# Sandwich transformer layer: projection weights staged as f32 slabs and cast on ScalarE, first norms earlier, 1/std behind a batch's exponentials

### What is the reference?

```python
x = x + LN(attn(LN(x)))       # causal attention with q, k, v, o projections and biases
x = x + LN(ffn(LN(x)))        # relu(x @ Wq1.T + b1) @ Wq2.T + b2
# Wq1, Wq2 ternary: clip(round(W / (mean|W| + 1e-5)), -1, 1)
```

### What does the change do?

Wv, Wk and Wq are loaded as 24 f32 pieces of 512 KB into the four slab buffers that otherwise serve the feed-forward weights, and ScalarE casts each to bf16 (`cast`). The V bias and the slab loads of the feed-forward weights stand behind the first of them. Tiles 2 and 3 of x are loaded once a cast or two are done. The second norm is ahead of the first V result. Fourteen extra matmuls run at the start. K and Q results have six store buffers instead of four; the first loads of cached K, V and of Q come later in SyncE's order; the feed-forward slab sums are spread differently over the opening. In attention a batch's 1/std (in `at_begin`) comes behind its two exponentials; transposes of the attention output (`tro`) are allowed a batch or two later.

```diff
+NW = 24
+NST = 6
     ln1(0)
+    cast(1)
+    ln1(1)
+    cast(3)
     for t in range(4):
-        if t < 3:
-            ln1(t + 1)
         tr(t)
+        if t < 2:
+            ln1(t + 2)
+        if t > 0:
+            cast(1)
         qjob("v", 0, t, 0)
     for t in range(4):
         ln1(4 + t)
+        cast(1)
         qjob("v", 0, t, 1)
...
             qjob("v", 1, tl, half)
+            cast(1)
     for g in range(2):
         for j in range(8):
             qjob("k", g, j)
+            if len(casts) < 24:
+                cast(1)
...
-    for r in range(NB):
-        qs.append(("kvload", r))
...
-    for q in range(3):
-        qs.append(("qload", q))
     qs.append(("bsq", 0))
...
+    for q in range(3):
+        qs.append(("qload", q))
+    for r in range(NB):
+        qs.append(("kvload", r))
...
         if job[0] == "tro":
-            return job[1] < state["otr"]
+            return job[1] < state["otr"] and state["batch"] > state["otr_at"][job[1]] + 1
...
-            at_begin()
             steps += [("qk", n), ("qk", n + 1)]
+            at_begin()
...
-        s_stK = [sb(r1, f"s_stK{i}", [128, 512], BF16) for i in range(4)]
+        s_stK = [sb(r1, f"s_stK{i}", [128, 512], BF16) for i in range(NST)]
...
+                elif t >= 2:
+                    e.wait_ge(a_cast, t - 1)
                 e.dma_start(s_xb[t % 4][:], rows(d_x, t)).then_inc(m_xb[t % 4], 16)
...
-            cast_load(s_wv, d_wvT, m_wv[0], slice(0, 512))
-            for k in range(2):
-                m = e.memset(s_stV[k][:], 1.0)
-            m.then_inc(p_ones, 1)
-            e.wait_ge(m_wv[0], 16)
+            for n in range(4):
+                load_weights(n)
             e.dma_start(s_bv[:], d_bv).then_inc(m_bv, 16)
-            cast_load(s_wv, d_wvT, m_wv[1], slice(512, D))
-            e.wait_ge(m_wv[1], 16)
-            cast_load(s_wk, d_wkT, m_wk)
-            e.wait_ge(m_wk, 16)
-            cast_load(s_wq, d_wqT, m_wq)
...
+                if s[0] == "cast":
+                    e.wait_ge(a_cast, s[1] + 1)
+                    if s[1] + 4 < NW:
+                        load_weights(s[1] + 4)
+                    else:
+                        load_slab(s[1] + 4 - NW)
...
+            for k in range(14):
+                e.matmul(pO[0], s_ident[:], s_stV[0][:, 0:512], start=True, stop=True)
...
+                if s[0] == "cast":
+                    n = s[1]
+                    e.wait_ge(m_g[n % 4], 16 * (n // 4 + 1))
+                    if n < 8:
+                        half, c = n // 4, 2 * (n % 4)
+                        e.activation(s_wv[:].rearrange("p (c d) -> p c d", c=DC)[:, c:c + 2, half * 512:half * 512 + 512],
+                                     s_gbuf[n % 4][:].rearrange("p (c d) -> p c d", c=2), AF.Identity).then_inc(a_cast, 1)
+                    else:
+                        c = n % 8
+                        e.activation((s_wk if n < 16 else s_wq)[:, c * D:(c + 1) * D], s_gbuf[n % 4][:],
+                                     AF.Identity).then_inc(a_cast, 1)
```

More of the change, by code:

```diff
@@ L67, in gamma, with cast @@
             slabs["gamma"] += 1
+    casts = []
+    def cast(n):
+        for _ in range(n):
+            qs.append(("cast", len(casts)))
+            casts.append(0)
     for t in range(4):
@@ L95, in plan @@
             qjob("q", g, j)
-            gamma(1)
+            if j % 2 == 0:
+                gamma(1)
             if g == 1 and j % 2 == 1:
@@ L125, in plan @@
             qs.append(("bmm", 15))
-        if j == 3:
+        if j == 2:
             qs.append(("bound",))
-        if j % 2 == 1:
-            gamma(1)
+        if j == 6:
+            qs.append(("spread",))
+        gamma(1)
     P["qjobs"] = qjobs
@@ L166, in plan @@
         for j in range(8):
-            stream.append(("q", g, j))
             if g == NG - 1:
+                stream.append(("tro", j) if j < 4 else ("tr3", j - 4))
                 if 0 < j < 5:
                     stream += [("wo", j - 1, 0), ("wo", j - 1, 1)]
-                stream.append(("tro", j) if j < 4 else ("tr3", j - 4))
+            stream.append(("q", g, j))
     last_k, last_proj = ("k", NG - 1, 7), ("q", NG - 1, 7)
@@ L181, in plan @@
     steps = P["steps_a"]
-    state = {"mm": 0, "otr": 0, "tro": 0, "ln3": 0, "proj": True, "keys": True, "slab": 0.0, "budget": 0.0}
+    state = {"mm": 0, "otr": 0, "tro": 0, "ln3": 0, "proj": True, "keys": True, "slab": 0.0, "budget": 0.0,
+             "batch": 0, "otr_at": {}}
     def window_ready(w, g, pr):
@@ L235, in fill @@
         state["budget"] = min(state["budget"], 4.0) + rate
+        state["batch"] += 1
         done = []
@@ L279, in loads_for_wo @@
             steps.append(("otr", state["otr"]))
+            state["otr_at"][state["otr"]] = state["batch"]
             state["otr"] += 1
@@ L286, in plan @@
                 steps.append(("ldwo",))
+            steps += [("qk", n), ("qk", n + 1)]
             at_begin()
-            steps += [("qk", n), ("qk", n + 1)]
             if b == 2 * g + 1 and q + 3 < len(pairs):
@@ L498, in build_program @@
         m_const, m_tri, m_bqk = sem("m_const"), sem("m_tri"), sem("m_bqk")
-        m_wv = [sem("m_wv0"), sem("m_wv1")]
-        m_wk, m_wq, m_wo = sem("m_wk"), sem("m_wq"), sem("m_wo")
+        m_wo = sem("m_wo")
         m_bv, m_bo, m_b2 = sem("m_bv"), sem("m_bo"), sem("m_b2")
@@ L504, in build_program @@
         m_g = [sem(f"m_g{i}") for i in range(4)]
-        m_stK = [sem(f"m_stK{i}") for i in range(4)]
+        m_stK = [sem(f"m_stK{i}") for i in range(NST)]
         m_stV = [sem(f"m_stV{i}") for i in range(2)]
@@ L514, in build_program @@
         m_y = [sem("m_y0"), sem("m_y1")]
-        c_ones, p_ones = sem("c_ones"), sem("p_ones")
+        c_ones, a_cast = sem("c_ones"), sem("a_cast")
         a_sq, t_sq, v_bmax, a_brow, v_brow = (sem(n) for n in ("a_sq", "t_sq", "v_bmax", "a_brow", "v_brow"))
@@ L551, in stored_wait @@
                 k = kq_of[job]
-                e.wait_ge(m_stK[k % 4], 16 * (k // 4 + 1))
+                e.wait_ge(m_stK[k % NST], 16 * (k // NST + 1))
         n_kq, n_v = len(kq_of), len(v_of)
@@ L612, in store @@
                     dst = d_kv[j, g, :, 0:512] if job[0] == "k" else d_q[j, g]
-                    e.dma_start(dst, s_stK[k % 4][:]).then_inc(m_stK[k % 4], 16)
+                    e.dma_start(dst, s_stK[k % NST][:]).then_inc(m_stK[k % NST], 16)
             for s in steps_q:
@@ L667, in load_slab, with load_weights @@
                 e.dma_start(s_gbuf[n % 4][:], d_w1[k] if k < 32 else d_w2[k - 32]).then_inc(m_g[n % 4], 16)
-            cast_load(s_wv, d_wvT, m_wv[0], slice(0, 512))
-            for k in range(2):
-                m = e.memset(s_stV[k][:], 1.0)
-            m.then_inc(p_ones, 1)
-            e.wait_ge(m_wv[0], 16)
-            e.dma_start(s_bv[:], d_bv).then_inc(m_bv, 16)
-            cast_load(s_wv, d_wvT, m_wv[1], slice(512, D))
-            e.wait_ge(m_wv[1], 16)
-            cast_load(s_wk, d_wkT, m_wk)
-            e.wait_ge(m_wk, 16)
-            cast_load(s_wq, d_wqT, m_wq)
+            def load_weights(n):
+                dst = s_gbuf[n % 4][:]
+                if n < 8:
+                    half, c = n // 4, 2 * (n % 4)
+                    src = d_wvT[c * 128:(c + 2) * 128, half * 512:(half + 1) * 512].rearrange("(c p) d -> p c d", p=128)
+                    dst = dst.rearrange("p (c d) -> p c d", c=2)
+                else:
+                    c = n % 8
+                    src = (d_wkT if n < 16 else d_wqT)[c * 128:(c + 1) * 128, :]
+                e.dma_start(dst, src).then_inc(m_g[n % 4], 16)
+            for n in range(4):
+                load_weights(n)
+            e.dma_start(s_bv[:], d_bv).then_inc(m_bv, 16)
             e.dma_start(s_brow[0][:], d_bqr).then_inc(m_brow[0], 16)
             e.dma_start(s_brow[1][:], d_bkr).then_inc(m_brow[1], 16)
-            for n in range(4):
-                load_slab(n)
             for s in steps_q:
-                if s[0] == "gamma":
+                if s[0] == "cast":
[4 more added lines that the diff above has]
+                        load_slab(s[1] + 4 - NW)
+                elif s[0] == "gamma":
                     e.wait_ge(v_gam, s[1] + 1)
@@ L738, in proj @@
                     result_wait(e, ("tr", 4 * g + tl))
[L739 to L743, removed]
                 for c in range(k0, k1):
                     cs = slice(c * 128, (c + 1) * 128)
+                    if job[0] == "v" and job[1:3] == (0, 0) and c % 2 == 0:
+                        e.wait_ge(a_cast, 4 * job[3] + c // 2 + 1)
+                    elif job[0] == "k" and job[1:] == (0, 0):
+                        e.wait_ge(a_cast, 8 + c + 1)
+                    elif job[0] == "q" and job[1:] == (0, 0):
+                        e.wait_ge(a_cast, 16 + c + 1)
                     if job[0] == "tr":
@@ L778, in prog_pe @@
                     m.then_inc(t_sq, 1)
-                elif s[0] == "bound":
+                elif s[0] == "spread":
```

(38 more changed lines are left out.)

### Where does the old version spend its time?

The page is one execution under the profiler, slowest core; times in us unless marked ns, Lnnn a source line. Parts: engine busy times, 40 slices in busy tenths (PEclk is TensorE's granted clock), DMA queues, the critical chain, the costliest instruction groups (busy, mean ns, idle before and its releaser), DMA issues.

```text
span 2276.7 us, 49206 instructions; the slowest of 8 cores (2267.0 to 2276.7 us)
## 1 busy us (share of the span) xinstructions
PE 2076.1 (91%) x17700; PEld 1056.8 (46%) x17700; DVE 1008.1 (44%) x1723; ACT 1329.6 (58%) x1613; POOL 150.6 (7%) x272
## 2 busy tenths in 40 slices
PE   4978897899988989899989998999889999999998
PEld 1433443445544544455445554455445544444443
DVE  3465775774235763432343234332433253442603
ACT  0235776778866786677767777777667722112130
POOL 1010020110000110000000000000000000000100
PEclk8989998999998999999999999999999999999999
DMA  8786899766354553322342223322432131221201
GB/s 165 209 279 192 241 280 257 219 196 186 104 153 134 182 181 113 122 83 60 97 145 87 58 82 126 111 65 62 127 128 62 52 104 65 75 93 37 95 17 65
DMA packets 164087, 290.73 MB, mean 128 GB/s; under 512 B 47760, under 2 KB 82576, under 8 KB 163856
## 3 DMA queue, kind: packets, MB, share of 16 engines
q1 hardware_dynamic: 121296, 144.18, 21.6%
q0 software_dynamic: 42560, 143.42, 20.8%
HBM read 229.34 MB, written 67.37 MB: 130 GB/s over the span
## 4 chain that ended last, share of the span: by engine, by line
PE 76%; DVE 8%; issue 7%; ACT 5%; DMA 4%; DVEq 0%; ACTq 0%; SPq 0%; POOL 0%; POOLq 0%
PE pF L874 15%; PE pF L884 11%; PE pS L803 11%; PE pO L823 9%; PE pS L884 6%; PE pF L756 6%; PE pS L874 5%; ACT s_PT L1182 4%; PE pF L750 3%; PE pF L865 3%; PE pS L756 2%; DVE s_st L899 2%; DVE s_st L900 2%; PE pS L865 1%; DMA KV<-s_stK 1%
## 5 line engine op out<-in xcount | busy, mean ns | idle before, releaser
L1182 ACT ACTIVATE s_PT<-pS,s_cneg 128x1024 bf16<-128x1024 f32 (+3 forms) x1152 | 1133.5, 1040 | 313.5 <-PE pS L803 312.5
L803 PE MATMUL pS<-s_q,s_kv 64*128 64x512 bf16 (+3 forms) x2304 | 364.3, 369 | 96.9 <-ACT s_PT L1182 92.6
L823 PEld LDWEIGHTS pO<-s_kv,s_PT 128*128 128x128 bf16 x8448 | 338.2, 98 | 141.2 <-issue 24.8
L874 PE MATMUL pF<-s_ln3T,s_w1q 128*128 128x512 bf16 x1536 | 368.4, 382 | 5.3 <-DVE s_ln3T L1059 4.8
L823 PE MATMUL pO<-s_kv,s_PT 128*128 128x65 bf16 x8448 | 358.5, 194 | 5.4 <-DVE s_PT L996 5.4
L884 PE MATMUL pF<-s_w2q,s_hT 128*128 128x512 fp8e4 x1376 | 332.8, 384 | 8.2 <-DVE s_z L1053 4.0
L1132 ACT ACTIVATE s_rstd<-s_st,s_eps 128x1 f32<-128x1 f32 x128 | 37.6, 294 | 418.3 <-DVE s_st L902 418.3
L1069 DVE TENSOR_SCALAR s_hT<-pF,s_b1T 128x512 bf16<-128x512 f32 x160 | 120.1, 750 | 274.6 <-PE pF L874 273.7
L874 PEld LDWEIGHTS pF<-s_ln3T,s_w1q 128*128 128x128 fp8e4 x1536 | 135.3, 98 | 196.7 <-issue 59.0
L884 PEld LDWEIGHTS pF<-s_w2q,s_hT 128*128 128x128 bf16 x1376 | 122.3, 98 | 175.7 <-issue 57.0
L803 PEld LDWEIGHTS pS<-s_q,s_kv 64*128 64x128 bf16 x2304 | 111.6, 93 | 186.1 <-issue 145.6
(11 more groups left out here) (111 smaller groups left out, 1514.1 us busy)
## 6 DMA issues: line engine op xcount, KB each, us to landing
s_kv<-KV SPq DMA_DIRECT2D x288, 260.0 KB, 2.8
s_gbuf<-w POOLq DMA_DIRECT2D x128, 512.0 KB, 5.4
s_xb<-x SPq DMA_DIRECT2D x32, 512.0 KB, 7.4
s_xr<-x POOLq DMA_DIRECT2D x32, 512.0 KB, 5.4
X<-s_z POOLq DMA_DIRECT2D x32, 512.0 KB, 3.0
s_tb<-X POOLq DMA_DIRECT2D x32, 512.0 KB, 6.0
y<-s_y POOLq DMA_DIRECT2D x32, 512.0 KB, 3.0
KV<-s_stV SPq DMA_DIRECT2D x16, 528.0 KB, 6.0
```

The costliest lines, as they stand in the source:

```text
L803: m = e.matmul(pS[n % 2][:, par * 512 + lo:(par + 1) * 512], kv[ro, (c % 4) * 128:(c % 4 + 1) * 128], s_q[q % 3][ro, lo:512], start=True, ...
L823: m = e.matmul(pO[par][:, t * 128:t * 128 + 65], s_PT[n % 4][:, par * 512 + t * 128:par * 512 + (t + 1) * 128], kv[:, vo:vo + 65], start=( ...
L874: m = e.matmul(bank, s_w1q[:, fc * 1024 + k * 128:fc * 1024 + (k + 1) * 128], s_ln3T[:, k * 512:(k + 1) * 512], start=(k == 0), stop=(k == ...
L1182: e.activation(hv(s_PT[n % 4][:])[:, :, lo:512], hv(pS[n % 2][:])[:, :, lo:512], AF.Exp, bias=s_cneg[:, pr:pr + 1], scale=0.125).then_inc( ...
```

### How fast was the old version?

| what | value |
|---|---|
| time, median of 3 runs | 2284.86 us (2284.65 to 2285.18) |
| profiled execution, its time | 2278.24 us |
| its span, slowest core (all: 2267.0 to 2276.7) | 2276.7 us |
| TensorE matmuls busy | 2076.1 us (91%) |
| ScalarE busy | 1329.6 us (58%) |
| VectorE busy | 1008.1 us (44%) |
| share of the last chain: TensorE, VectorE, issue, ScalarE, DMA | 76%, 8%, 7%, 5%, 4% |

### What was predicted before the run?

TensorE was taken to bound the kernel nearly everywhere; 30 us from the opening (up to the first scores; 22 loads, 8 Q store) and 40 us from attention gave 2215 us, range 2185 to 2250.

### What happened to the run time?

Run time went down by 3.4%.

| | before | after |
|---|---|---|
| time, median of 4 runs | 2285.02 us | 2205.95 us (2205.0 to 2211.11) |
| ratio, 95% interval | | 0.9659 (0.9642 to 0.9675) |
| span of the profiled execution, slowest core | 2276.7 us (core 0) | 2203.4 us (core 5) |
| K results start, mean of the 8 cores | 79.0 us | 73.4 us |
| first scores, mean of the 8 cores | 211.8 us | 192.0 us |

The kernel takes 79 us less, near the forecast of 2215 us. In the means 20 us of it lie in the opening and 57 us in the attention stage; the rest behind the last scores did not move. Times and ratios are of fast executions, in which neither die (cores 0 to 3, 4 to 7) was over 1% longer than the other. Means of cores are worked out from the first and last start of the matmuls in question on each core of the profiled execution, one per kernel.

A forecast was written before the change was run, and what follows sets the result against it.

The forecast's parts named there:

- 1/std behind the exponentials: Attention stage: statistics get two microseconds more, recovering 40 of TensorE's 92.3 us of waits for exponentials; ScalarE has little slack per batch.
- The staged weights: Opening: weight slabs in small pieces, bias no longer ahead, let K results start earlier than 80.6 us, about 22 us gained.
- the loads decide: Opening, after the first V: about 13 MB of x, V and K weights at 225 GB/s take some 58 us.
- The earlier first V result: Opening: the first V result, whose eviction waited for the V bias until 25.8 us, comes at about 14 us.
- The Q phase: Opening, Q store of 19.57 us: six store buffers and later cache loads give back some 8 us.
- The casts on ScalarE: Opening: 24 casts, about 1 us each by the exponentials' size, fit into ScalarE's idle time.
- The way to the other side: Casts delay 1/std, four slab buffers throttle weights, opening loses 20 us, late norms eat attention's gain: 2300 us; slower 0.05.

### Why was the prediction right, and which of its steps was wrong?

The kernel went from 2285 to 2206 us; 2215 was forecast. The main cause is the one that was named: 1/std behind the exponentials gives 47 of the 79 us when it is turned alone. Around it the sum is in part luck. Of its 70 us, 30 were to come from the opening and 40 from attention; measured in the means of the cores were 20 (24 on the four cores whose clock stayed up) and 57. One term was wrong and was made good by gains that the forecast had not counted, one was put down to the wrong part, and one was too small.

- **The main cause, 1/std behind the exponentials (40 us forecast, about 50 measured).** The forecast said that the next exponentials stand behind a 1/std whose statistics are not ready, and that the turn gives back 40 of TensorE's 92.3 us of waits for exponentials. That mechanism is shown from both sides: turned alone in the kernel before it gives 2234.0 us against 2280.7 (47 us), and turned back in the kernel after it takes that away again (2252.2 us; from 0.9659 to 0.9875 of the time before, some 49 us). ScalarE's idle time ahead of 1/std fell from 106.7 to 25.4 us and TensorE's waits for exponentials from 92.3 to 25.7 us, with that one turn. The time from the first to the last scores fell by 49.7 us. The term was sized too small, because it took ScalarE's short slack in a batch for a limit: 66.6 us of these waits went. Not all of it is gain, since VectorE now gets 1/std later (it waits 63.1 us for it, 37.0 before): with the same turn waits for masks rose from 5.4 to 18.3 us and those for banks that VectorE empties from 4.0 to 11.9. The Trainium skill, PSUM — Partial Sum Buffer, section Engine vs sequencer instructions, calls ScalarE's queue strict FIFO; the trace agrees: an exponential whose scores were done by 251.4 us began at 254.00 us, right behind a 1/std that had waited 1.89 us.
- **The staged weights (22 us forecast, none measured, and a net loss).** The step that failed is that "the loads decide" when the K results can start: 13 MB at 225 GB/s by 58 us. K did start some 6 us earlier than before (in the means 73.4 for 79.0 us), but with the weights loaded and converted by the queue as before it starts at 70.6 us, no later. K stands behind the transpose of the eighth tile (64.9 us before, 55.5 after, 57.5 with the old loads, on the profiled cores) and eight V results; from the start of that transpose to K it is 15.5 to 17.9 us. The earlier first V result was forecast rightly (14 us, measured 13.1), but it bought nothing: VectorE then waited 8.2 us for x tiles, and 0.4 us with the old loads. All in all the staged weights, with the x tiles that wait for their casts, made the kernel slower: without them it takes 2196.7 us at 0.9618 of the time before, against 0.9659 with them, some 9 us. Ahead of the first scores they cost about 2 us in the means of the cores (186.4 against 188.6 and 188.9); the 192.0 us in the change's own profile have some 3 us more from the lower clock of one die. The rest of the 9 us lies behind the first scores (from first to last 1556.3 us against 1559.0 and 1562.6 with staged weights), and its cause stays open. Larger transfers do not explain it: the software queue shows 15.9 MB up to 110 us, 10.6 with the old loads, but it counts converted loads at bf16 size (1024 KB for half of Wv), and its packets took no more time (50.9% and 53.6% of the DMA engines' time).
- **The Q phase (8 us forecast, about 9 measured, for another reason).** From the first Q result to the first V of the third group it took 38.7 us before and 30.1 after, in the means (29.4 where no die's clock was low). That was put down to six store buffers and later cache loads. With both put back it takes 33.3 us. Only when the slab sums were put back too, one behind every Q result instead of every second, does it take 43.1 us; then a Q store takes 18.28 us again, TensorE waits 8.8 us for it, and the first scores come at 203.7 us (2220.6 us, 0.9716). So most of this term hung on the feed-forward slabs of 512 KB that were loaded in the same stretch, and the prediction did not count the slab sums at all. How much they do with six buffers and later loads was not run.
- **The casts on ScalarE** take 1.04 to 1.06 us each, as estimated from the exponentials. The way to the other side, that they and the four buffers throttle the opening, was right in its sign but not in its size: some 9 us for the staged weights in all, about 2 of them in the opening, and not 20. TensorE waited 6.0 us for casts, where it had waited 8.0 us for the load.
- **The rest.** In parts of the time before: 3.41% in all, less 2.10% for 1/std and 0.57% for stores with slab sums, and 0.41% added that the staged weights cost, leave 1.15%, some 26 us, for what was not run alone: second norm ahead of the first V result, extra matmuls, the bound's later spread, bias load, and what these parts do to each other. In the means of the cores three places hold most of it: K starts 8.4 us earlier with the old weight loads too (79.0 to 70.6 us); from the first V of the third group to the first scores it takes 59.4 us instead of 66.4; and with 1/std ahead again attention still gains 5 us. The norms' order is the likely one up to K, since the eighth transpose comes 7 us earlier with the old loads too, but that is argued from the traces only. The later transposes of the attention output give nothing (2204.5 us without them).

### What carries over to other kernels?

On an engine that works in order, put the short step that waits for another engine behind the long work that is ready, not ahead of it; look for idle time of that engine ended by a tiny instruction's input, with the bottleneck waiting one step later. A load that is waited for in the chain is worth an earlier arrival only up to the next thing that the same stage needs, so follow the stage to its last input before you price it. When small stores land late, count what large transfers run beside them before you add buffers: here putting those closer together again cost 10 us of the Q phase, and taking two buffers and the order of the loads back 4. Before you read a difference of a few microseconds from means of cores, look whether one die ran at another clock.

### What was not expected of the hardware?

TensorE's granted clock in the change's profile is 0.81 in stretches in which it is busy without a gap. Windows of TensorE in the kernel after (us, busy us, clock, DMA share, GB/s), two of core 5, then 60 to 120 us of core 5 and of core 1:

```profile
70.00:75.00 5.00, 5.00 (x21) 0.81 0.86 245
...
115.00:120.00 5.00, 5.00 (x25) 1.00 0.87 289
```

```profile
60.00:120.00 60.00, 60.00 (x254) 0.90 0.94 265
```

```profile
60.00:120.00 60.00, 60.00 (x292) 1.00 0.86 268
```

At 0.81 it does 21 matmuls in 5 us instead of 25. That lies between the two levels 0.5 (1.2 GHz) and 1.0 (2.4 GHz). From 60 to 120 us the four cores of this die are at 0.89 to 0.90, those of the other die at 0.96 to 1.00, and all cores but one of the kernel with the old weight loads at 1.00 (that one 0.98). It cost this die some 7 us by the first scores (195.5 us for 188.6). The Trainium skill, TensorE: Matmul & The Clock Gate, section Seeing it yourself, tells of a peak-current limit that takes a whole die to 13/16 of the clock (0.8125); the 0.81 and the die's four cores agree with it. That page of the Trainium skill expects this clock of sustained dense matmuls on all cores; here the measurement differs, for the other die ran the same matmuls at 0.96 to 1.00. The kernel with the transposes as before, with staged weights as well, shows 0.97 to 1.00 there, so the staged weights do not bring it every time.

The fourteen extra matmuls at 6.06 us did not keep the clock up: from 15 to 25 us it was granted at 0.60 on the profiled core, with TensorE busy 3.14 of 10 us while it waited for casts and x, and at 0.50 to 0.78 on the eight.
